# Order of steps in the local layers: both groups of value products of a unit side by side

**Trace summary.** The page is one execution under the profiler, slowest core; times in us unless marked ns, Lnnn a source line. Parts: engine busy times, 40 slices in busy tenths (PEclk is TensorE's granted clock), DMA queues, the critical chain, the costliest instruction groups (busy, mean ns, idle before and its releaser), DMA issues.

```text
span 836.2 us, 18624 instructions; the slowest of 8 cores (827.4 to 836.2 us)
## 1 busy us (share of the span) xinstructions
PE 771.1 (92%) x7244; PEld 528.6 (63%) x7244; DVE 570.7 (68%) x1172; ACT 522.3 (62%) x951; POOL 367.3 (44%) x469
## 2 busy tenths in 40 slices
PE   8999898899999999999999999999988999999998
PEld 6764476556565666565565656565666788765677
DVE  3869454788878887888788878888772634347332
ACT  2654323677777777777777777777763666515453
POOL 3044305674747574757575757565641000200000
PEclk9999998999999999999999999999996999999999
DMA  7400000211113111311222131112052000410000
GB/s 214 167 2 0 1 1 7 51 58 58 27 52 91 57 27 57 86 58 28 75 66 59 27 84 58 57 31 74 20 172 73 32 1 1 154 47 2 1 1 7
DMA packets 21554, 43.54 MB, mean 52 GB/s; under 512 B 7677, under 2 KB 10972, under 8 KB 20060
## 3 DMA queue, kind: packets, MB, share of 16 engines
q1 hardware_dynamic: 21468, 42.36, 17.2%
HBM read 31.21 MB, written 0.13 MB: 37 GB/s over the span
## 4 chain that ended last, share of the span: by engine, by line
PE 58%; DVE 15%; ACT 11%; issue 10%; POOL 4%; DMA 0%; SPq 0%; ACTq 0%; DVEq 0%; POOLq 0%
PE PS L1029 11%; PE PS L1006 6%; PE PS L1517 5%; PE PS L1528 5%; PE PS L161 5%; DVE ARENA L1201 4%; ACT L1080 2%; PE PS L129 2%; PE PS L1065 2%; PE PS L989 2%; ACT ARENA L1137 2%; PE PS L1066 2%; POOL ARENA L1272 2%; PE PS L979 1%; DVE ARENA L1166 1%
## 5 line engine op out<-in xcount | busy, mean ns | idle before, releaser
L1272 POOL TENSOR_TENSOR ARENA<-ARENA 128x256 f32<-128x256 f32 x192 | 135.0, 727 | 77.4 <-DVE ARENA L1201 77.4
L1029 PE MATMUL PS<-WQKV,Y 128*128 128x512 f32 x288 | 154.1, 629 | 9.2 <-DVE ARENA L1201 5.8
L145 POOL TENSOR_TENSOR LN_R<-LN_S,NHALF 128x2 f32<-128x2 f32 (+1 forms) x32 | 21.6, 681 | 244.0 <-DVE LN_S L140 244.0
L1201 DVE TENSOR_TENSOR ARENA<-PS,ARENA 128x1024 f32<-128x1024 f32 x96 | 117.1, 1220 | 11.8 <-ACT ARENA L1123 11.7
L1259 POOL TENSOR_TENSOR ARENA<-ARENA 128x384 f32<-128x384 f32 x96 | 78.8, 827 | 66.6 <-DVE ARENA L1168 66.6
L1279 POOL TENSOR_TENSOR ARENA<-ARENA 128x512 f32<-128x512 f32 x96 | 97.2, 1043 | 4.5 <-ACT ARENA L1116 3.6
L1123 ACT ACTIVATE ARENA<-PS 128x512 f32<-128x512 f32 x96 | 57.3, 597 | 60.9 <-PE PS L1029 60.9
L1006 PEld LDWEIGHTS PS<-ARENA,MOEW 128*64 128x64 f32 x1536 | 51.0, 143 | 28.2 <-ACT ARENA L1085 26.4
L1548 ACT ACTIVATE ARENA<-PS,M_B 128x256 f32<-128x256 f32 x96 | 44.9, 473 | 36.8 <-PE PS L1517 36.7
L1085 ACT ACTIVATE ARENA<-PS 128x512 f32<-128x512 f32 x96 | 57.4, 597 | 13.5 <-PE PS L989 13.5
L1159 DVE TENSOR_REDUCE ARENA<-PS 128x4 f32<-128x384 f32 x96 | 51.9, 541 | 19.9 <-PE PS L979 19.1
(11 more groups left out here) (342 smaller groups left out, 1544.4 us busy)
## 6 DMA issues: line engine op xcount, KB each, us to landing
WQKV<-L1F_qkv SPq DMA_DIRECT2D x12, 768.0 KB, 4.8
MOEW<-MOEW SPq DMA_DIRECT2D x36, 256.0 KB, 3.4
MOEW<-L2F_w SPq DMA_DIRECT2D x4, 1024.0 KB, 6.6
MOEW<-L3F_w SPq DMA_DIRECT2D x4, 1024.0 KB, 6.1
WO<-L1F_wo SPq DMA_DIRECT2D x6, 512.0 KB
W<-L1F_w SPq DMA_DIRECT2D x6, 341.0 KB
MOEW<-MOEW SPq DMA_DIRECT2D x12, 128.0 KB, 3.2
MOEW<-L0F_g SPq DMA_DIRECT2D x1, 1024.0 KB, 6.9
```

The source lines that it names most:

```text
L1029: pe.matmul(PS[:, proj_bank(p), :], tokens(i % NS)[:, t * P:(t + 1) * P], W_QKV[:, g, q, :], start=True, stop=True).then_inc(p_proj, 1)
L1201: dve.tensor_tensor(L_T12[p % 2].rearrange("p k (h d) -> p k h d", h=8), raw, both, ALU.mult).then_inc(p_t12, 1)
L1272: ins = pool.tensor_tensor(qk[:, :, v, :], t1[:, :, v, :], t2[:, :, 1 - v, :], ALU.add)
```

**Starting point.**

| What | Value |
|---|---|
| Time, median of 3 runs | 837.73 us (836.2 to 852.1) |
| Time of the profiled execution, and its span on the slowest core | 836.2 us, 836.2 us |
| Spans of the eight cores | 827.4 to 836.2 us |
| TensorE matmuls busy | 771.1 us (92%) |
| VectorE, ScalarE, GpSimd busy | 68%, 62%, 44% |
| Chain that ended last | TensorE 58%, VectorE 15%, ScalarE 11%, issue 10%, GpSimd 4% |
| 474 to 540 us, in the local layers | TensorE 61.46 of 66 us, VectorE 53.99, ScalarE 50.52, granted clock 1.00 |

**Reference program.**

```python
def local_attention(q, k, v):              # 16 heads of 64, windows of 32
    ...
    bk2, bv2 = (look(bk), look(bv))        # each window sees itself and the one before
    sim = jnp.einsum('bhwie,bhwje->bhwij', bq, bk2) * QK_SCALE
    sim = jnp.where(mask, -jnp.finfo(sim.dtype).max, sim)
    attn = jax.nn.softmax(sim, -1)
    out = jnp.einsum('bhwij,bhwje->bhwie', attn, bv2)
    return out.reshape(b, h, n, d)

for i in range(DEPTH):
    x = attn_layer(shift_tokens(x), Wqkv[i], q_scale[i], k_scale[i], Wo[i]) + x
    x = ffn_layer(shift_tokens(x), ln_g[i], ln_b[i], W1[i], b1[i], W2[i], b2[i]) + x
```

**Change tried.** In the middle pairs, on TensorE, step 0C0 goes from between 2P2 and 2P3 to just ahead of 0C1, behind 1S1. Step 1C0 goes from between 1T2 and 1T3 to just ahead of 1C1, behind 3P2. On ScalarE, 0D0 goes from ahead of 0T3 to behind it; 1D0 stays where it was, ahead of 3P2. The first pair's lists get the same (there, 2P3 goes ahead of 0D0 too). The list of the last pairs is as it was.

```diff
         ORDER = {
-            "pe": "0T0 1S0 2P0 0T1 2P1 0T2 2P2 0C0 2P3 0T3 1S1 0C1 2P4 2P5 1S2 2P6 2P7 1S3 2P8 2P9 1T0 2S0 1T1 3P0 3P1 "
-                  "1T2 1C0 1T3 3P2 1C1 3P3 2F0 2S1 2F1 3P4 2F2 3P5 2F3 2S2 3P6 2F4 3P7 2F5 2F6 3P8 2S3 3P9 2F7",
-            "act": "0F6 0X2 1P8 1P9 0X3 0T0 2P0 0T1 2P1 0T2 1X0 2P2 2P3 0D0 0T3 2R 2P4 2P5 1X1 2P6 2P7 1X2 2P8 2P9 1T0 "
+            "pe": "0T0 1S0 2P0 0T1 2P1 0T2 2P2 2P3 0T3 1S1 0C0 0C1 2P4 2P5 1S2 2P6 2P7 1S3 2P8 2P9 1T0 2S0 1T1 3P0 3P1 "
+                  "1T2 1T3 3P2 1C0 1C1 3P3 2F0 2S1 2F1 3P4 2F2 3P5 2F3 2S2 3P6 2F4 3P7 2F5 2F6 3P8 2S3 3P9 2F7",
+            "act": "0F6 0X2 1P8 1P9 0X3 0T0 2P0 0T1 2P1 0T2 1X0 2P2 2P3 0T3 0D0 2R 2P4 2P5 1X1 2P6 2P7 1X2 2P8 2P9 1T0 "
                   "1X3 0D1 1T1 3P0 1T2 3P1 1T3 1D0 3P2 1D1 3P3 3R 2X0 2F1 3P4 3P5 2X1 2F3 2F4 3P6 3P7 2F5",
...
         START = {
...
-                  "2P1 0C0 2P2 0T2 2P3 0T3 1S1 0C1 2P4 2P5 1S2 2P6 2P7 1S3 2P8 2P9 1T0 2S0 1T1 3P0 3P1 1T2 1C0 1T3 3P2 1C1 3P3 2F0 "
+                  "2P1 2P2 0T2 2P3 0T3 1S1 0C0 0C1 2P4 2P5 1S2 2P6 2P7 1S3 2P8 2P9 1T0 2S0 1T1 3P0 3P1 1T2 1T3 3P2 1C0 1C1 3P3 2F0 "
...
-                   "0T1 1X0 2P1 2P2 0T2 0D0 2P3 0T3 2R 2P4 2P5 1X1 2P6 2P7 1X2 2P8 2P9 1T0 0D1 1X3 1T1 3P0 3P1 1T2 1T3 1D0 3P2 1D1 "
+                   "0T1 1X0 2P1 2P2 0T2 2P3 0T3 0D0 2R 2P4 2P5 1X1 2P6 2P7 1X2 2P8 2P9 1T0 0D1 1X3 1T1 3P0 3P1 1T2 1T3 1D0 3P2 1D1 "
```

**Outcome.** The kernel now needs 0.56% more time.

The changed kernel took 841.8 to 844.0 us, the kernel before 836.2 to 839.6 us. The ratio is 1.0056, with a 95% interval of 1.0037 to 1.0075: about 0.6% slower, some 4.7 us. (These figures leave out four of the eight runs of the changed kernel, in which two cores of one die ran at a lower clock, and the three slow ones of the eight of the kernel before, 852.1 to 857.3 us; the medians of all eight are 853.6 and 839.5 us.)

A forecast was written before the change was run, and what follows sets the result against it. TensorE, issuing nearly without a gap in local layers, was taken as the bound. A 0.15 us gain against 0.7 to 0.85 us loss a pair gave 6 to 8 us over 11 to 12 pairs: 844.5 us, range 838 to 851.

The forecast's parts named there:

- Moving 0C0 ahead of 0C1: First unit, TensorE: hides a copy wait of 0.69 us, opens 0.55 us on a table product; net gain about 0.15 us.
- The table load of the square root slips: First unit, ScalarE: the load moves from 337.69 to about 338.3 us behind a copy, and slack was expected to take that.
- The hole between 1T2 and 1T3: Second unit, TensorE: the later transposes need the bank a copy frees; without value products between, TensorE stands some 0.7 us.
- the square of 3P2: Second unit, ScalarE: about 1.2 us later behind a copy; following table products, root and exponential slip 0.8 to 0.9 us.
- In sum 0.55 to 0.7 us a pair: Whole change: gain about 0.15 us against loss 0.7 to 0.85 us a pair, over 11 to 12 pairs, under 1%.
- It could end not slower: Rival: later TensorE waits absorb the new hole and an earlier projection brings VectorE 0.5 us; about 834 us, no separate chance.

**Why the prediction was right, and which of its steps missed.**

The kernel became slower by 0.60 us in each middle pair of units, and the main cause is a wait for shared PSUM banks that the move of 1C0, the second unit's first group of value products, uncovered. All transposes of probabilities go through one pair of banks, so the last of them (1T3) can't begin before ScalarE has copied the one ahead (1T2) out of it. With 1C0 gone from between them TensorE stood idle for 0.79 us there in every middle pair: the copy ended at 309.98 us and 1T3 started at 310.12. With the second unit's part of the change alone a pair took 0.76 us more than before, with the first unit's part alone 0.16 us less. With 1T3 sent to other banks and the order left as in the change, the pair went from 41.77 back to 41.29 us, so 0.48 us of the 0.76 us came back. The 0.28 us that stayed are 0.23 us ahead of the output projection, where the next projection (3P2) now waited 0.21 us for a product of VectorE, a wait that the first one had hidden, and about 0.05 us behind it. The wait for the banks is the kernel's own semaphore, as 1T3 would overwrite what the copy reads. The Trainium skill, "PSUM — Partial Sum Buffer", section "PSUM bank collisions raise a hardware error", says besides that two engines must not touch one bank on the same partitions at once; no run here shows such a collision.

The prediction added up these steps; each is the time of TensorE in one pair. P steps are projections, 2P0 to 2P5 those that run under the first unit and 3P0 to 3P5 those under the second, and C steps are groups of value products.

- *Moving 0C0 ahead of 0C1 closes the wait of 0C1 for a copy and opens one at 2P3 for a product of VectorE, a gain of 0.15 us.* The mechanism was right. By starts of steps the closed wait was worth 0.80 us and the new one at 2P3 cost 0.66 us, so 0.14 us. But the stretch up to 2P4 shrank by 0.28 us. The other 0.15 us are a term that the prediction lacked: the two groups of value products take 2.01 us from their start to the next projection when they stand side by side, and 1.08 us each apart.
- *The table load of the square root slips by 0.6 us on ScalarE, and slack takes it.* The size was right (0.64 us, measured from 2P0), the second half wrong. The root came 0.41 us later, GpSimd's work on the keys with it, and TensorE lost 0.13 us between 2P4 and 3P0. With the root put ahead of the copy 0D0 those 0.13 us came back.
- *The hole between 1T2 and 1T3 costs about 0.7 us.* Right: 3P0 to the output projection grew by 0.71 us. It is 0.86 us by the starts of 1T2 and 1T3, less the 0.15 us of the value products side by side. The forecast counted to the end of the copy, and 1T3 started 0.14 us after it; that this and the missing term cancel is luck.
- *On ScalarE the square of 3P2 comes 1.2 us late, behind the copy 1D0, and adds up to 0.15 us.* Measured from 3P0 it came 1.37 us late and the root behind it 0.95 us, more than forecast; yet with 1D0 put behind the square the pair gained only 0.05 us. So TensorE did not wait for the rest of the delay.
- *In sum 0.55 to 0.7 us a pair, 6 to 8 us.* The pair is right at 0.60 us: -0.28, +0.13, +0.71 and +0.05 make +0.61 us. The first two make the forecast's own -0.15 us, but only because two misses, a gain of 0.13 us too small and a loss of 0.13 us left out, cancel by luck. The stretch from the first output projection to the eleventh grew by 6.1 us, but the kernel's time by 4.7 us, below the forecast of 6.8 us (844.5 less 837.7). As the forecast range, 838 to 851 us, begins at the time of the kernel before, the total alone would bear out little; the pairs do. The missing part lies outside the stretch. From the eleventh output projection to the twelfth the cores took 41.7 to 44.4 us before and 40.5 to 44.4 us after (means 43.1 and 42.2), where the granted clock from 620 to 640 us was between 0.67 and 0.83 and differed from core to core. That the difference of these means belongs to the change is not shown; the five kernels of the experiments span 39.0 to 44.4 us at the same place.
- *It could end not slower, at 834 us, if later waits absorb the hole between 1T2 and 1T3.* They took nothing of it: the stretch from the output projection to the end of the feed-forward block stayed within 0.1 us of what it was.

**What to carry to other kernels.**

A short step between two steps that share a PSUM buffer can be the cover for the copy between them, as 1C0 was here; before moving it away, look up what the second of the two waits for, and put something else there or give that step banks of its own. Where one move closes a wait and another opens one, cost them apart: here the first unit's part alone was 0.16 us a pair better than before, and the second's 0.76 us worse. And with a whole difference of half a per cent, the distance between the same instruction in successive pairs settles what the total time can't: summed over nine pairs, 369 to 377 us, it agreed within 0.35 us on all eight cores of each kernel, while single pairs alternated by up to 0.25 us.

**What the runs showed of the hardware.**

- The same value products took 0.15 us less when two groups of 32 matmuls ran as 64 in a row (2.01 us to the start of the projection, against 1.08 us twice). What makes the difference was not tried.
- A table load ran where it stands in ScalarE's order, whether or not the function behind it had its input. With a copy ahead of it the load ran from 340.62 to 341.90 us and the square root followed at 341.91, though its input was there at 341.44. Put ahead of that copy, the load ran from 337.99 to 339.27 us and the root waited for its input until 340.38. The Trainium skill, "ScalarE: Activation LUTs", section "What ACT_TABLE_LOAD costs", gives about 1283 ns for the load, with which the 1.28 us of this trace agree, and a drain of about 1380 ns on top. No drain is seen here, and the trace decides: the copy ahead of the load ended at 340.60, and from there to the root's start are 1.31 us.
